# Feed-forward of a Mamba2 layer: down two groups behind its product, four banks of sums, a shared ring of four banks

**Profiler page.** How to read it: one execution, slowest core, us unless ns; L and a number is a source line. 1 busy time by engine, 2 the same in 40 slices (tenths; PEclk the granted TensorE clock), 3 DMA queues, 4 the chain that set the end, 5 groups by cost and what they waited for, 6 DMA issues and landing times.

```text
span 871.2 us, 14499 instructions
## 1 busy us (share of the span) xinstructions
PE 725.8 (83%) x4951; PEld 425.9 (49%) x4972; DVE 684.9 (79%) x1272; ACT 536.4 (62%) x1065; POOL 291.8 (33%) x285
## 2 busy tenths in 40 slices
PE   0257879989889899899898967666699999999997
PEld 0146656665565566655655634222234544444443
DVE  5486787978879979889789799799887677876661
ACT  4575566757756776777567642455666676676651
POOL 6001031111201310212013122266776656566640
PEclk9988789989999999999999996878999999999999
DMA  8102310110120201101102132300000000010011
GB/s 341 53 3 59 82 27 26 50 27 25 52 51 26 51 26 50 27 26 50 27 25 51 50 116 81 121 0 1 0 1 1 2 0 1 1 50 1 0 72 74
DMA packets 16430, 37.57 MB, mean 43 GB/s; under 512 B 3616, under 2 KB 3808, under 8 KB 15328
## 3 DMA queue, kind: packets, MB, share of 16 engines
q1 hardware_dynamic: 16352, 36.59, 14.4%
HBM read 27.41 MB, written 9.18 MB: 42 GB/s over the span
## 4 chain that ended last, share of the span: by engine, by line
PE 43%; issue 27%; DVE 16%; ACT 7%; POOL 6%; POOLq 0%; DVEq 0%; ACTq 0%; DMA 0%
PE f_pQ L1338 7%; PE f_pQ L1339 7%; POOL late L771 4%; PE f_pD L1351 4%; PE f_pD L1352 4%; PE pA L331 4%; PE pA L333 4%; PE pA L332 4%; PE f_pD L1350 3%; PE pY L402 1%; DVE wf L1516 1%; DVE f_parts_b L1524 1%; DVE acc L883 1%; DVE xs L931 1%; POOL late L782 1%
## 5 line engine op out<-in xcount | busy, mean ns | idle before, releaser
L331 PE MATMUL pA<-m_xt_h,early_w_in_h 128*128 128x259 f16 x576 | 167.6, 291 | 49.5 <-DVE early_w_in_l L1089 23.6
L333 PE MATMUL pA<-m_xt_h,early_w_in_l 128*128 128x259 f16 x576 | 166.1, 288 | 0.0
L332 PE MATMUL pA<-m_xt_l,early_w_in_h 128*128 128x259 f16 x576 | 166.0, 288 | 0.0
L1457 POOL TENSOR_TENSOR f_parts_a<-f_parts_a,f_parts_b 128x512 f32<-128x512 f32 x88 | 114.6, 1303 | 117.6 <-DVE f_parts_b L1524 117.6
L771 POOL TENSOR_TENSOR late<-late 128x256 f32<-128x256 f32 (+2 forms) x96 | 58.0, 604 | 210.2 <-ACT late L622 204.9
L883 DVE SCALAR_TENSOR_TENSOR acc<-raw,conv_w,acc 128x256 f32<-128x256 f32 x216 | 105.7, 524 | 21.1 <-ACT raw L553 18.6
L1524 DVE SCALAR_TENSOR_TENSOR f_parts_a<-f_pQ,early_gsc,f_parts_a 128x512 f32<-128x512 f32 x88 | 65.8, 748 | 50.6 <-ACT f_parts_a L1384 40.8
L1384 ACT ACTIVATE f_parts_a<-f_pQ,early_gsc 128x512 f32<-128x512 f32 x88 | 60.4, 686 | 73.0 <-PE f_pQ L1339 72.4
L331 PEld LDWEIGHTS pA<-m_xt_h,early_w_in_h 128*128 128x128 f16 x576 | 59.9, 104 | 79.8 <-DVE early_w_in_l L1089 24.0
L1338 PE MATMUL f_pQ<-early_w_in_l,early_word 128*128 128x512 f16 x176 | 72.6, 412 | 30.1 <-DVE f_parts_b L1524 13.7
L551 ACT ACTIVATE acc<-pA,conv_b,conv_w 128x256 f32<-128x256 f32 x72 | 40.3, 559 | 53.6 <-PE pA L333 53.5
(11 more groups left out here) (214 smaller groups left out, 1589.8 us busy)
## 6 DMA issues: line engine op xcount, KB each, us to landing
late<-in_w_in SPq DMA_DIRECT2D x4, 1152.0 KB, 13.5
early_reused<-in_u SPq DMA_DIRECT2D x8, 512.0 KB, 3.4
seg_r<-seg_scratch SPq DMA_DIRECT2D x16, 256.0 KB, 5.2
late<-in_u SPq DMA_DIRECT2D x8, 512.0 KB, 3.5
x_scratch<-late SPq DMA_DIRECT2D x8, 512.0 KB, 2.8
out<-f_o SPq DMA_DIRECT2D x3, 1024.0 KB, 4.4
decay<-in_w_out SPq DMA_DIRECT2D x1, 2048.0 KB, 8.1
early_w_in_h<-x_scratch SPq DMA_DIRECT2D x2, 1024.0 KB, 7.8
```

Of the source, the lines that this page charges most:

```text
L331: nc.tensor.matmul(out, a_h, b_h, start=start, stop=False)
L332: nc.tensor.matmul(out, a_h, b_l, start=False, stop=False)
L333: return nc.tensor.matmul(out, a_l, b_h, start=False, stop=stop)
L1457: pool.tensor_tensor(a, a, part_b[:, gu, G % 2, :], ALU.add).then_inc(s_c, 1)
```

**Timings so far.**

- median of 3 runs: 869.38 us (864.43 to 873.19)
- the profiled execution, its own time: 873.03 us
- its span in the profile: 871.2 us
- granted TensorE clock, mean: 0.946 of full
- PE busy: 725.8 us, 83% of the span
- DVE busy: 684.9 us, 79%
- ACT busy: 536.4 us, 62%
- POOL busy: 291.8 us, 33%

**Computes.**

```python
x = x + _L0_attn_ref(_layernorm(x), ...)          # mixer, not touched
x = x + _L0_ffn_ref(_layernorm(x), ...)

def _L0_ffn_ref(x, gate_up_packed, gate_up_scales, down_packed, down_scales):
    I = gate_up_packed.shape[0] // 2
    w_gu = _dequant_fp4(gate_up_packed, gate_up_scales, GROUP_SIZE)   # a scale for each 128 inputs
    w_down = _dequant_fp4(down_packed, down_scales, GROUP_SIZE)
    gate_up = jnp.einsum('bsh,oh->bso', x, w_gu)
    gate, up = (gate_up[..., :I], gate_up[..., I:])
    h = jax.nn.silu(gate) * up
    y = jnp.einsum('bsi,hi->bsh', h, w_down)
    rms = jnp.sqrt(jnp.mean(y * y, axis=-1, keepdims=True) + EPS)
    return y / rms
```

**Patch.** The down product of a group is no longer left to the next block: it follows its group by two groups (`DOWN_LAG = 4` half groups), for all four tiles of rows in turn, so that four banks of sums are open at once. `down_units` says which units (group, tile) run after which half group: none in a block's half groups 4 and 5, three in 6 to 9, two in the others. The ring for gate and up has four banks instead of five, and the transposes for the next block take their turn in it in place of a bank of their own; `ring_use` numbers the uses and `banks_released` says which semaphore value frees each. ScalarE takes the four sums out in groups 1 and 2 of the next block, and the root-mean-square and the output of a block follow one block later, no longer two. The weights of down are made one group earlier.

```diff
-QB = 5
+QB = 4
+DOWN_LAG = 4
+DOWN_UNITS = [0, 0, 3, 3, 3, 3]
 WG = GT * GC // 4
 DW = D_MODEL // 4
 NNEWTON = 12
+def banks_released():
+    freed = []
+    for G in range(NBF * GT):
+        i, g = G // GT, G % GT
+        for f in range(8 * G, 8 * G + 8):
+            freed.append(("odd" if f % 2 else "even", f // 2 + 1))
+        if i + 1 < NBF and 6 <= g < 6 + NTF:
+            freed.append(("low", (i + 1) * NTF + g - 6 + 1))
+    return freed
+def ring_use(G, j):
+    i, g = G // GT, G % GT
+    turned = min(i, NBF - 1) * NTF + (min(max(g - 6, 0), NTF) if i + 1 < NBF else 0)
+    return 8 * G + turned + j
+def down_units(slot):
+    i, r = max(slot - DOWN_LAG, 0) // (2 * GT), max(slot - DOWN_LAG, 0) % (2 * GT)
+    done = lambda n: sum(DOWN_UNITS[:n]) + 2 * max(n - len(DOWN_UNITS), 0)
+    return [(i, u) for u in range(done(r), done(r + 1))] if slot >= DOWN_LAG and i < NBF else []
 def gate_up_pairs(q):
...
     junk = sb("f_junk", [P, D_MODEL])
     ssq = sb("f_ssq", [P, 2, NTF])
     last = sb("f_last_rms", [P, 2, NTF])
-    pD = [bank(f"f_pD{b}") for b in range(2)]
-    pQ = [bank(f"f_pQ{b}") for b in range(2)]
-    pT = bank("f_pT")
-    pQ = pQ + [bank(f"f_pQ{b}") for b in range(2, QB)]
-    pT0 = [pT, pQ[0], pQ[1], pQ[3]]
-    pEnd = [pD[0], pD[1], pQ[2], pQ[3]]
+    pD = [bank("f_pD0"), bank("f_pD1")]
+    pQ = [bank("f_pQ0"), bank("f_pQ1"), bank("f_pQ2")]
+    pD = pD + [bank("f_pD2")]
+    pQ = pQ + [bank("f_pQ3")]
+    pD = pD + [bank("f_pD3")]
+    pT0 = [pQ[2], pQ[0], pQ[1], pQ[3]]
+    released = banks_released()
     NG = NBF * GT
     s_sc = sem("gate_up_scales_loaded")
...
         return head, body
     def tensor(pe):
+        def bank_free(use):
+            if use >= QB:
+                kind, count = released[use - QB]
+                pe.wait_ge({"even": s_eva, "odd": s_evd, "low": s_tl}[kind], count)
         def transposes(i, t):
             pe.wait_ge(s_xn, i * NTF + t + 1)
+            bank = pT0[t]
             if i > 0:
-                pe.wait_ge(s_tl, i * NTF + t)
-            bank = pT if i > 0 else pT0[t]
+                use = ring_use((i - 1) * GT + 6 + t, 8)
+                bank_free(use)
+                bank = pQ[use % QB]
             for k in range(KD):
                 ins = nc.tensor.transpose(bank[:, k * P:(k + 1) * P], xn[:, t, k * P:(k + 1) * P], ident[:])
             ins.then_inc(s_tp, 1)
-        def fill(i, g, gu, k):
-            f = 8 * (i * GT + g) + 4 * gu + k
-            before = f - QB
-            reached(pe, s_evd if before % 2 else s_eva, before // 2 + 1)
+        def fill(G, gu, k):
+            i, g = G // GT, G % GT
+            use = ring_use(G, 4 * gu + k)
+            bank_free(use)
             w = wv[:, k, g * GC + gu * P:g * GC + gu * P + P]
-            nc.tensor.matmul(pQ[f % QB][:, :], w, xt_h[i % 2][:, k, :], start=True, stop=False)
-            nc.tensor.matmul(pQ[f % QB][:, :], w, xt_l[i % 2][:, k, :], start=False, stop=True).then_inc(s_fill, 1)
-
-        def down(i, u, out):
-            t, g = u // GT, u % GT
+            nc.tensor.matmul(pQ[use % QB][:, :], w, xt_h[i % 2][:, k, :], start=True, stop=False)
+            nc.tensor.matmul(pQ[use % QB][:, :], w, xt_l[i % 2][:, k, :], start=False, stop=True).then_inc(s_fill, 1)
+        def down(i, u):
+            g, t = u // NTF, u % NTF
             ts = slice(t * P, (t + 1) * P)
             if t == 0:
                 pe.wait_ge(s_hl, i * GT + g + 1)
                 if i == 0:
                     pe.wait_ge(s_wl, g + 1)
             if g == 0:
-                reached(pe, s_q, 2 * (i * NTF + t - 1))
-            nc.tensor.matmul(out[:, :], h_h[i % 2][:, g, ts], wd_h[:, g, :], start=g == 0, stop=False)
-            nc.tensor.matmul(out[:, :], h_l[i % 2][:, g, ts], wd_h[:, g, :], start=False, stop=False)
-            ins = nc.tensor.matmul(out[:, :], h_h[i % 2][:, g, ts], wd_l[:, g, :], start=False, stop=g == GT - 1)
+                reached(pe, s_q, 2 * ((i - 1) * NTF + t + 1))
+            nc.tensor.matmul(pD[t][:, :], h_h[i % 2][:, g, ts], wd_h[:, g, :], start=g == 0, stop=False)
+            nc.tensor.matmul(pD[t][:, :], h_l[i % 2][:, g, ts], wd_h[:, g, :], start=False, stop=False)
+            ins = nc.tensor.matmul(pD[t][:, :], h_h[i % 2][:, g, ts], wd_l[:, g, :], start=False, stop=g == GT - 1)
             if g == GT - 1:
                 ins.then_inc(s_d, 1)
...
         def body():
             pe.wait_ge(*ends["x1_ready"])
             pe.wait_ge(s_wv, 1)
-            for i in range(NBF):
-                pe.wait_ge(s_tl, (i + 1) * NTF)
-                for g in range(GT):
-                    for gu in range(2):
-                        for k in range(KD):
-                            fill(i, g, gu, k)
-                        if i > 0:
-                            for u in range(4 * g + 2 * gu, 4 * g + 2 * gu + 2):
-                                down(i - 1, u, pD[u // GT % 2])
-                    if i + 1 < NBF and 6 <= g < 6 + NTF:
-                        transposes(i + 1, g - 6)
-            pe.wait_ge(s_eva, 4 * NG)
-            pe.wait_ge(s_evd, 4 * NG)
-            for u in range(NTF * GT):
-                down(NBF - 1, u, pEnd[u // GT])
+            for G in range(NG):
+                i, g = G // GT, G % GT
+                if g == 0:
+                    pe.wait_ge(s_tl, (i + 1) * NTF)
+                for gu in range(2):
+                    for k in range(KD):
+                        fill(G, gu, k)
+                    for block, u in down_units(2 * G + gu):
+                        down(block, u)
+                if i + 1 < NBF and 6 <= g < 6 + NTF:
+                    transposes(i + 1, g - 6)
+            for slot in range(2 * NG, 2 * NG + DOWN_LAG):
+                for block, u in down_units(slot):
+                    down(block, u)
         return head, body
     def scalar(act):
         def even(G, gu, n):
             g, f = G % GT, 8 * G + 4 * gu + 2 * n
             act.wait_ge(s_fill, f + 1)
-            act.activation((part_a, part_b)[n][:, gu, G % 2, :], pQ[f % QB][:, :], ACT.Copy,
+            bank = pQ[ring_use(G, 4 * gu + 2 * n) % QB]
+            act.activation((part_a, part_b)[n][:, gu, G % 2, :], bank[:, :], ACT.Copy,
                            scale=gsc[:, g, gu, 2 * n:2 * n + 1]).then_inc(s_eva, 1)
         def silu(G):
...
                         w_hi(n)
                 if i + 1 < NBF and 6 <= g < 6 + NTF:
                     xt_hi(i + 1, g - 6)
-                if i > 0 and g in (3, 6, 9):
-                    squares(i - 1, g // 3 - 1, pD[(g // 3 - 1) % 2])
-                    down_out(i - 1, g // 3 - 1, pD[(g // 3 - 1) % 2])
-                if i > 1 and g == 0:
-                    squares(i - 2, NTF - 1, pD[1])
-                    down_out(i - 2, NTF - 1, pD[1])
+                if i > 0 and g in (1, 2):
+                    for t in range(2 * g - 2, 2 * g):
+                        squares(i - 1, t, pD[t])
+                        down_out(i - 1, t, pD[t])
             silu(NG - 1)
             h_hi(NG - 1)
-            squares(NBF - 2, NTF - 1, pD[1])
-            down_out(NBF - 2, NTF - 1, pD[1])
             for t in range(NTF):
-                squares(NBF - 1, t, pEnd[t])
+                squares(NBF - 1, t, pD[t])
                 act.wait_ge(s_q, 2 * (NBF - 1) * NTF + 2 * t + 1)
                 act.activation(last[:, 0, t:t + 1], ssq[:, (NBF - 1) % 2, t:t + 1], ACT.Sqrt, scale=1.0 / D_MODEL,
                                bias=eps[:, 0:1]).then_inc(s_q, 1)
...
                 unpacking(g, slot)
             if i + 1 < NBF:
                 next_norm(i + 1, g, slot)
-            if i > 1:
-                block_out(i - 2, g, slot)
+            if i > 0:
+                block_out(i - 1, g, slot)
         def scale_maximum():
             dve.wait_ge(s_sc, 16)
...
                 odd(G, 1, 1)
                 between(G, 4)
             product(NG - 1)
-            rms_var(NBF - 2)
-            for n in range(1, NNEWTON):
-                newton(s_rq, rq, NBF - 2, n)
-            for t in range(NTF):
-                out(NBF - 2, t)
             for t in range(NTF):
                 dve.wait_ge(s_q, 2 * (NBF - 1) * NTF + 2 * t + 2)
                 dve.reciprocal(last[:, 1, t:t + 1], last[:, 0, t:t + 1]).then_inc(s_rr, 1)
                 dve.wait_ge(s_rr, t + 1)
                 dve.wait_ge(s_out[(NBF - 1) % 2], 16 * (NBF // 2 - 1))
-                dve.scalar_tensor_tensor(o[(NBF - 1) % 2][:, t, :], pEnd[t][:, :], last[:, 1, t:t + 1], x[NBF - 1][:, t, :],
+                dve.scalar_tensor_tensor(o[(NBF - 1) % 2][:, t, :], pD[t][:, :], last[:, 1, t:t + 1], x[NBF - 1][:, t, :],
                                          ALU.mult, ALU.add).then_inc(s_o, 1)
         return head, body
     return sync, tensor, scalar, gpsimd, vector
-DOWN_AT = [[], [], [0], [1], [2], [3], [4], [5], [6], [7, 8], [9, 10]]
+DOWN_AT = [[], [0], [1], [2], [3], [4], [5], [6], [7], [8], [9, 10]]
 def build(nc, d):
```

(5 more changed lines are left out.)

**Effect.** Slower: a run takes 2.0% more time than it did.

The changed kernel takes 885.07 us, median of 4 runs (880.75 to 888.36), against 867.63 for the kernel before: 1.0198 times as long, 95% interval 1.0155 to 1.0241. That is slower by 17 us, where 873 was forecast.

What follows compares the result with a forecast made beforehand. The prediction took VectorE to hold the feed-forward's first block and TensorE the later ones. Its terms, 869.4 - 19 + 12 + 5 + 5, gave 872 us, or 873 with something for what was overlooked; range 859 to 885.

Steps and rivals of the forecast that it cites:

- within 1%: Whole kernel: time within 1% of the kernel before, chance 0.5; faster by over 1% 0.2, slower 0.3.
- The saving at the end: Tail after the last gate and up product: 24 down matmuls instead of 132, end at 852.3 instead of 871.2, 19 us saved.
- The transposes' bank: TensorE's fourth product behind the transposes waits for their bank, freed after VectorE's xt_lo: 1.5 us, eight times, 12 us lost.
- The ring of four: Gate and up ring: TensorE runs on four banks while ScalarE reads sums, within the 1.7 us for each of three blocks.
- The sums taken out in two groups: Two places per block: ScalarE spends 2.1 us in a row on sums; about 1.7 us for each of three blocks, 5 us.
- Block 0: First block: down matmuls stand ahead of products VectorE and ScalarE wait for; VectorE has little slack; an estimated 5 us added.
- The rival, faster at 855 us: Transposes' bank returned in time, first block's down free: only 19 us less 5 remain; faster by over 1%, chance 0.2.

**Why the prediction came out too low.**

The changed kernel took 885.07 us, 1.0198 times the time before; 873 was forecast, with 859 to 885 as the range, so the measurement lies on its upper end, and "within 1%", the likeliest case, didn't come. The main cause of the slowdown is that the transposes for the next block of 512 rows now take a bank of the ring for the gate and up products, which VectorE returns late, because in its order an odd product stands ahead of the transposes' last reader (the making of their low part). With that reader moved ahead, and nothing else changed, the kernel took 1.0021 times the time before (0.998 to 1.0062), and blocks 0 to 2 were 14.2 us shorter. So most of the 17 us of slowdown hang on that order. The second cause is that the first block's down product waits for its own weights: with that wait taken away as well, the block was 6.2 us shorter.

Term by term, 19 us less, 12 more for the transposes' bank, 5 for the sums taken out and 5 for block 0 were forecast. In the profiled executions it was 18.9 us less, and 17.0, 6.0 and 11.8 us more.

**The saving at the end.** The forecast was 19 us, from 132 down matmuls in the tail of which 24 remain. From the last silu to the end it is 15.5 us instead of 34.4, 18.9 us less. This step held.

**The transposes' bank.** The forecast was that the fourth product behind each transpose waits for VectorE, 1.5 us, eight times in blocks 1 and 2, 12 us. The mechanism held: the eight waits were 2.3, 1.4, 1.4 and 1.4 us in each block, 13.0 us in all. That it is VectorE's order and not the transposes' lateness was shown by running them 1.3 us earlier on TensorE: blocks 1 and 2 still took 79.6 and 77.6 us instead of 79.8 and 77.8. Too small was the term. From the start of one matmul to that of the next, the eight products came 2.4, 1.6, 1.6 and 1.6 us late in each block, 14.3 us in all. Behind the first wait of block 1, of 2.25 us, TensorE's clock was at its lower level: eight times it took 0.43 us from one matmul to the next instead of 0.21, 1.7 us more. With 4.1 us for the sums taken out, these make 20.1 of the 21.1 us by which blocks 1 and 2 together grew; most of the last 1.0 are three further products that came 0.2 to 0.4 us late. And the forecast priced no transposes in block 0, where VectorE was thought to hold everything; there moving the reader ahead gave back 3.0 us.

**The ring of four.** The forecast gave the smaller ring a cost only where four sums are taken out. In the kernel before, four banks instead of five alone cost 1.0109 times (1.005 to 1.0168), 6.6 us over the four blocks; four of the five new waits of blocks 1 and 2 came where ScalarE did the transposes' high part and the squares of a sum in a row. In the changed kernel those two no longer meet, and no run shows what the fifth bank would still be worth there.

**The sums taken out in two groups.** Forecast 1.7 us for each of blocks 1 to 3, 5 us. Block 3, which has no transposes, grew by 1.9 us. In the groups concerned four of its products began 0.85, 0.63, 0.60 and 0.49 us after the matmul ahead of them instead of 0.21, 1.7 us in all; the same places of blocks 1 and 2 cost 2.1 us each. This step held.

**Block 0.** Here the prediction failed. It put 5 us, called an estimate, on the down matmuls that now stand ahead of the products that VectorE and ScalarE wait for. Block 0 grew by 11.8 us, from 83.3 to 95.1. The term wasn't worked out from a chain, and it missed the wait that weighed most. Down follows its group by two groups, but in block 0 the weights for it are made just then, on VectorE, ScalarE and GpSimd, and GpSimd's part, wd_l (the low part of the weights), is ready up to 2.4 us after TensorE asks for it. Taking that wait away (with the transposes' reader moved ahead in both kernels) cut block 0 from 92.1 to 85.9 us; taking out the first ten groups' down product altogether, to 82.7, which is 0.6 us less than in the kernel before. Of the 12.4 us between 95.1 and 82.7, 3.0 thus belong to the transposes' bank, 6.2 to the wait for wd_l, and 3.2 to all that the prediction had named.

GpSimd's making of wd_l also takes VectorE's time. The Trainium skill ("SBUF — State Buffer", section "Who interferes with whom") says that a VectorE instruction with two inputs in SBUF contends with a GpSimd instruction that reads SBUF, and that the pair of ports which they share is an exclusive lock. The trace agrees: VectorE's product h took 1.57 us where it started 0.13 us behind GpSimd's 1.15 us for wd_l, and 0.68 us in block 1's first group, where no wd_l is made. But this is no part of the slowdown: six of block 0's eleven such products took 1.55 us or more in the changed kernel, and six in the kernel before.

**The rival, faster at 855 us.** It needed the transposes' bank returned in time and the down work of block 0 for free. Even with the reader moved ahead and no wait for wd_l, the kernel took 864.73 us, 0.9959 times the time before (0.9921 to 0.9997); blocks 1 and 2 still took 73.2 us each instead of 68.1 and 68.4. From start to start, 2.1 us of that lie in each block where the sums are taken out, 1.8 us behind its first transpose, where a wait of 1.6 us remains, and 0.3 us behind each of the other three.

**What to carry to other kernels.**

When a tile joins a ring of buffers, price not the number of buffers but the time to its return: follow every reader of the tile through the order of its engine, to the first instruction that itself waits for the engine at the head of the ring. A reader whose data are ready belongs ahead of one that must wait for the producer; here that exchange of two instructions shortened the three blocks with transposes by 14.2 us. Work moved into the idle time of a stage needs its inputs at that time: look up, for each, when the stage makes it.

**What the runs showed of the hardware.**

After the wait of 2.25 us in block 1, TensorE ran at its lower level (1.2 GHz) for some 3 us in the midst of a busy block. The granted clock from 695 to 698 us is 0.50, and behind the wait of block 2, from 774 to 776, it is 1.00. The matmuls behind the wait, and two of the windows:

```profile
694.38 0.45 PE L1374 MATMUL f_pQ<-xt_h,early_word 128*128 128x512 f16 x1 [2.25 <-DVE early_w_in_l L1610]
694.62 0.63 PE L1375 MATMUL f_pQ<-xt_l,early_word 128*128 128x512 f16 x1
695.05 0.63 PE L1386 MATMUL f_pD<-wd_h,h_h 128*128 128x512 bf16 x1
695.48 0.63 PE L1387 MATMUL f_pD<-wd_h,h_l 128*128 128x512 bf16 x1
...
695.00:696.00 1.00, 1.00 (x4) 0.40 (x3) 0.78 (x3) 0.00 (x0) 0.00 (x0) 0.50 0.00 0
...
775.00:776.00 1.00, 1.00 (x7) 0.45 (x5) 0.67 (x2) 0.00 (x0) 0.32 (x1) 1.00 0.00 0
```

The same wait in block 2, 2.26 us long, before the product at 774.21, left the clock at full speed. So a wait of this length can cost twice, and does not always.
